# Edge positions counted in two chunks of columns, with the record scatter begun after the first

## What was changed

The block that counted positions and built the records ends after the offsets. The position loop moves into the block of the scatter, as `place_edges`. It runs twice, on columns 0 to 95 and on columns 96 to 391, each time over NB = 25 blocks instead of 26; the first pass stores the last value of each running sum in `carry`, from which the second pass goes on. The sum into `pos` is taken one turn later than the product, in its own buffer `prod`. After each pass the steps on `pos` run on those columns, and `s_ready` is raised; GpSimd waits for it ahead of columns 0 and 96. The record fields that don't depend on `pos` are written first. The clearing of `acc` moves from VectorE to GpSimd in the first block, the transfers of the block numbers move into the second block, ahead of the zero fills, and the normalization on VectorE comes after both passes.

```diff
--- before.py
+++ after.py
@@ -289,6 +289,9 @@
         s_tot = sem("s_tot")
         s_gb = sem("s_gb")
         s_gbd = sem("s_gbd")
+        s_zero = sem("s_zero")
+        s_zeroed = sem("s_zeroed")
+        s_ready = sem("s_ready")
         blk_i = sb("blk_i", [P, 2, J], I32)
         blk = sb("blk", [P, 2, J], F32)
         loc_i = sb("loc_i", [P, 2, J], I32)
@@ -297,6 +300,8 @@
         cnt = sb("cnt", [P, NK, 2], F32)
         bnum = sb("bnum", [P, NK], F32)
         scan = sb("scan", [P, 2, J], F32)
+        prod = sb("prod", [P, 2, J], F32)
+        carry = sb("carry", [P, 2, NB], F32)
         pos = sb("pos", [P, 2, J], F32)
         onesj = sb("onesj", [P, J], F32)
         gi = sb("gi", [P, 2, NK], I32)
@@ -320,12 +325,14 @@
         tot = ctx.enter_context(nc.psum_tensor(tagged(nc, "tot"), [P, NK * 2], F32))
         le = sb("le", [P, 2, G, NB], F32)
 
+        placed = Shared()
         with nc.Block() as block:
 
             @block.gpsimd
             def _(pool):
                 nc.gpsimd.iota(bnum[:, :], [[1, NK]], base=0, channel_multiplier=0,
                                allow_small_or_imprecise_dtypes=True).then_inc(s_cnt, 1)
+                nc.gpsimd.memset(k.acc[:, :, :], 0.0).then_inc(s_zero, 1)
 
             @block.vector
             def _(dve):
@@ -385,34 +392,8 @@
                 nc.vector.tensor_scalar(gbt_i[:, :, :], gbt_f[:, :, :], float(NB - 1), None, ALU.min).then_inc(s_gb, 1)
                 nc.vector.tensor_scalar(gb_i[:, 0:1], gb_f[:, 0:1], float(NB - 1), None, ALU.min).then_inc(s_gb, 1)
                 nc.vector.tensor_scalar(gb_i[:, 1:2], gb_f[:, 1:2], float(T), None, ALU.min).then_inc(s_gb, 1)
-                base = c.n
-                with dve.Fori(0, NK) as b:
-                    c = Chain(dve, s_chain, base + b * 4)
-                    m = pick(mask, b, slice(None), slice(None)).rearrange("p a k j -> p (a k) j")
-                    for n in range(2):
-                        c.mark(nc.vector.tensor_tensor_scan(scan[:, n, :], onesj[:, :],
-                                                            pick(mask, b, n, slice(None)).rearrange("p a j -> p (a j)"),
-                                                            offs[:, n, ds(b, 1)], ALU.mult, ALU.add))
-                    dve.wait_ge(s_chain, c.base + c.n)
-                    c.done(nc.vector.tensor_tensor(scan[:, :, :], scan[:, :, :], m, ALU.mult))
-                    c.done(nc.vector.tensor_tensor(pos[:, :, :], pos[:, :, :], scan[:, :, :], ALU.add))
-                c = Chain(dve, s_chain)
-                c.n = base + NK * 4
-
-                c.done(nc.vector.tensor_copy(pos_i[:, :, :], pos[:, :, :]))
-                c.mark(nc.vector.tensor_scalar(tile_i[:, :, :], pos_i[:, :, :], 7, None, ALU.arith_shift_right))
-                c.done(nc.vector.tensor_scalar(pos_i[:, :, :], pos_i[:, :, :], P - 1, None, ALU.bitwise_and))
-                c.done(nc.vector.tensor_scalar(pos[:, :, :], pos_i[:, :, :], float(TT), None, ALU.mult))
-                c.done(nc.vector.tensor_tensor(pos[:, :, :], pos[:, :, :], tile_i[:, :, :], ALU.add))
-                c.done(nc.vector.scalar_tensor_tensor(out=pos[:, :, :], in0=mask[:, NB, :, :], scalar=float(SPARE),
-                                                      in1=pos[:, :, :], op0=ALU.mult, op1=ALU.add))
-                for n, col in ((0, 5), (1, 3)):
-                    c.mark(nc.vector.tensor_scalar(R[:, :, col], pos[:, n, :], float(SPARE), None, ALU.min))
-                c.mark(nc.vector.tensor_scalar(R[:, :, 0], k.keys[:, 1, :], float(NP - 1), None, ALU.min))
-                c.mark(nc.vector.tensor_copy(R[:, :, 2].bitcast(F32), k.wts[:, :]))
-                c.mark(nc.vector.tensor_copy(R[:, :, 4].bitcast(F32), k.keys[:, 0, :]))
-                c.mark(nc.vector.tensor_copy(R[:, :, 1].bitcast(F32), loc[:, 0, :]))
                 dve.wait_ge(s_chain, c.n)
+                placed.n = c.n
 
             @block.tensor
             def _(pe):
@@ -420,6 +401,68 @@
                 c2 = cnt[:, :, :].rearrange("p b k -> p (b k)")
                 nc.tensor.matmul(pref[:, :], k.tri[:, :], c2, start=True, stop=True)
                 nc.tensor.matmul(tot[:, :], k.ones[:, 0:P], c2, start=True, stop=True).then_inc(s_tot, 1)
+
+        AHEAD = 8
+        BATCHES = J // AHEAD
+        CUT = 12 * AHEAD
+
+        def place_edges(dve):
+            V = nc.vector
+            c = Chain(dve, s_chain)
+            c.n = placed.n
+            c.mark(V.tensor_scalar(R[:, :, 0], k.keys[:, 1, :], float(NP - 1), None, ALU.min))
+            c.mark(V.tensor_copy(R[:, :, 2].bitcast(F32), k.wts[:, :]))
+            c.mark(V.tensor_copy(R[:, :, 4].bitcast(F32), k.keys[:, 0, :]))
+            c.mark(V.tensor_copy(R[:, :, 1].bitcast(F32), loc[:, 0, :]))
+            c.done(V.memset(prod[:, :, :], 0.0))
+            for lo, hi in ((0, CUT), (CUT, J)):
+                cols = slice(lo, hi)
+                first = lo == 0
+                start = c.n
+                each = 5 if first else 4
+                with dve.Fori(0, NB) as b:
+                    c = Chain(dve, s_chain, start + b * each)
+                    dve.wait_ge(s_chain, c.base)
+                    for n in range(2):
+                        at = offs[:, n, ds(b, 1)] if first else carry[:, n, ds(b, 1)]
+                        c.mark(V.tensor_tensor_scan(scan[:, n, cols], onesj[:, cols],
+                                                    pick(mask, b, n, cols).rearrange("p a j -> p (a j)"), at, ALU.mult, ALU.add))
+                    c.mark(V.tensor_tensor(pos[:, :, cols], pos[:, :, cols], prod[:, :, cols], ALU.add))
+                    dve.wait_ge(s_chain, c.base + c.n)
+                    c.mark(V.tensor_tensor(prod[:, :, cols], scan[:, :, cols],
+                                           pick(mask, b, slice(None), cols).rearrange("p a k j -> p (a k) j"), ALU.mult))
+                    if first:
+                        c.mark(V.tensor_copy(carry[:, :, ds(b, 1)], scan[:, :, CUT - 1:CUT]))
+                c = Chain(dve, s_chain)
+                c.n = start + NB * each
+                dve.wait_ge(s_chain, c.n)
+                c.done(V.tensor_tensor(pos[:, :, cols], pos[:, :, cols], prod[:, :, cols], ALU.add))
+                c.done(V.tensor_copy(pos_i[:, :, cols], pos[:, :, cols]))
+                c.mark(V.tensor_scalar(tile_i[:, :, cols], pos_i[:, :, cols], 7, None, ALU.arith_shift_right))
+                c.done(V.tensor_scalar(pos_i[:, :, cols], pos_i[:, :, cols], P - 1, None, ALU.bitwise_and))
+                c.done(V.tensor_scalar(pos[:, :, cols], pos_i[:, :, cols], float(TT), None, ALU.mult))
+                c.done(V.tensor_tensor(pos[:, :, cols], pos[:, :, cols], tile_i[:, :, cols], ALU.add))
+                c.done(V.scalar_tensor_tensor(out=pos[:, :, cols], in0=mask[:, NB, :, cols], scalar=float(SPARE),
+                                              in1=pos[:, :, cols], op0=ALU.mult, op1=ALU.add))
+                for n, col in ((0, 5), (1, 3)):
+                    c.mark(V.tensor_scalar(R[:, cols, col], pos[:, n, cols], float(SPARE), None, ALU.min))
+                dve.wait_ge(s_chain, c.n)
+                dve.sem_inc(s_ready, 1)
+
+        s_sent = [sem(f"s_sent{n}") for n in range(2)]
+        norm = Norm(nc, k, sb)
+        with nc.Block() as block:
+
+
+            @block.vector
+            def _(dve):
+                place_edges(dve)
+                dve.wait_ge(k.sems.x, 32)
+                norm.on_vector(dve)
+
+            @block.scalar
+            def _(act):
+                norm.on_scalar(act)
 
             @block.sync
             def _(sp):
@@ -431,29 +474,6 @@
                 for n in range(2):
                     sp.dma_start(k.gb[:, n, 2 * U:2 * U + P], k.gb_d[n, :, :].rearrange("g k -> k g")).then_inc(s_gbd, 16)
                     sp.dma_start(k.gbt[:, n, G:G + G * P], k.gbt_d[n, :, :].rearrange("p g -> (p g)").unsqueeze(0)).then_inc(s_gbd, 16)
-                sp.wait_ge(s_gbd, 112)
-
-        AHEAD = 8
-        BATCHES = J // AHEAD
-        s_sent = [sem(f"s_sent{n}") for n in range(2)]
-        norm = Norm(nc, k, sb)
-        s_zero = sem("s_zero")
-        s_zeroed = sem("s_zeroed")
-        with nc.Block() as block:
-
-
-            @block.vector
-            def _(dve):
-                nc.vector.memset(k.acc[:, :, :], 0.0).then_inc(s_zero, 1)
-                dve.wait_ge(k.sems.x, 32)
-                norm.on_vector(dve)
-
-            @block.scalar
-            def _(act):
-                norm.on_scalar(act)
-
-            @block.sync
-            def _(sp):
 
                 sp.wait_ge(s_zero, 1)
                 zeros = k.acc[:, :, :].rearrange("p b c -> p (b c)")
@@ -467,6 +487,7 @@
                 tables = (k.tab_bwd, k.tab_gc, k.tab_agnn, k.tab_gat)
                 for table in tables:
                     sp.dma_start(table[NP:NP + 1, :], zeros[0:1, 0:table.shape[1]]).then_inc(s_zeroed, 16)
+                sp.wait_ge(s_gbd, 112)
```

(2 more changed lines are left out.)

## The computation

```python
h = jnp.maximum(_layernorm(x, axis=-1), 0.0)
x = x + _L0_gnn_ref(h, edge_weight, edge_index)
...
# in _L0_gnn_ref
row, col = (edge_index[0], edge_index[1])
msg_fwd = w * x[col, :c_half]
x_fwd = jax.ops.segment_sum(msg_fwd, row, num_segments=n)
...
msg_bwd = w * x[row, c_half:]
x_bwd = jax.ops.segment_sum(msg_bwd, col, num_segments=n)
```

## The kernel as it stood

| | us |
|---|---|
| median of 3 runs | 8841.71 |
| lowest and highest run | 8836.67, 8851.09 |
| span of the profiled execution | 8859.7 |
| busy: PE, DVE, POOL | 5932.5, 5321.9, 5298.3 |
| marks, counts and offsets end, position loop begins | 60.0 |
| position loop ends, last steps on `pos` begin | 174.5 |
| first scatter of records | 182.5 |
| zero fills of DRAM issued from | 188.5 |
| last scatter of records begins | 696.1 |

### One profiled run, no edit

The page is one execution under the profiler, slowest core; times in us unless marked ns, Lnnn a source line. Parts: engine busy times, 40 slices in busy tenths (PEclk is TensorE's granted clock), DMA queues, the critical chain, the costliest instruction groups (busy, mean ns, idle before and its releaser), DMA issues. The chain is left out here.

```text
span 8859.7 us, 153164 instructions
## 1 busy us (share of the span) xinstructions
PE 5932.5 (67%) x33056; PEld 4768.7 (54%) x33057; DVE 5321.9 (60%) x15225; ACT 3001.1 (34%) x7461; POOL 5298.3 (60%) x5307
## 2 busy tenths in 40 slices
PE   0004445535539918887887888788488878887886
PEld 0003445523338816775775776677366656665664
DVE  8002346654442246666666666666588868886887
ACT  0001100000012214443443443444366646654664
POOL 1777777757721126665665666666277747765774
PEclk9997657767769959998998999899799989998998
DMA  2401123333409913344335335334333443343334
GB/s 80 145 2 41 52 69 102 102 77 103 98 30 345 371 50 103 98 92 90 97 96 86 98 97 85 99 97 94 54 96 93 91 73 93 93 82 81 93 93 69
DMA packets 597318, 865.53 MB, mean 98 GB/s; under 512 B 273715, under 2 KB 411445, under 8 KB 595806
## 3 DMA queue, kind: packets, MB, share of 16 engines
q0 software_dynamic: 233280, 595.84, 28.6%
q1 hardware_dynamic: 363934, 268.70, 10.1%
HBM read 740.80 MB, written 125.29 MB: 98 GB/s over the span
## 5 line engine op out<-in xcount | busy, mean ns | idle before, releaser
L1713 POOL DMA_INDIRECT hs<-tab_agnn,rec x1952 | 1891.4, 969 | 945.4 <-issue 533.9
L2156 POOL DMA_INDIRECT hs<-tab_gat,rec x1464 | 1588.3, 1085 | 661.4 <-issue 421.4
L1779 DVE CUSTOM_DVE_ANT_0 prod<-psG,hs 128x256 f32<-128x256 f32 x1952 | 834.2, 480 | 561.8 <-DMA hs<-tab_agnn,rec 392.7
L1842 PE MATMUL psG<-HN,ohT 128*128 x3904 | 1000.2, 399 | 42.7 <-DVE lg L1779 37.2
L1859 PE MATMUL psV<-hs,pr 128*128 128x258 f32 x3904 | 1010.3, 406 | 0.0
L2188 DVE TENSOR_REDUCE mt<-psL 128x2 f32<-128x1024 f32 x732 | 861.6, 1216 | 200.3 <-PE psL L2309 116.3
L1796 ACT ACTIVATE prT<-cand,mn 128x512 f32<-128x512 f32 x488 | 352.4, 722 | 1466.0 <-DVE mn L1739 1447.3
L1859 PEld LDWEIGHTS psV<-hs,pr 128*128 128x128 f32 x3904 | 756.9, 204 | 99.9
L1842 PEld LDWEIGHTS psG<-HN,ohT 128*128 128x128 f32 x3904 | 723.0, 196 | 152.3 <-DVE lg L1779 51.1
L2325 PE MATMUL psV<-msg,oh 128*128 128x260 f32 x2928 | 748.8, 401 | 1.6 <-DVE msg L2233 1.4
L752 PE MATMUL psT<-ident,oh 128*128 128x128 f32 x416 | 103.3, 396 | 906.7 <-DVE oh L717 906.7
(11 more groups left out here) (341 smaller groups left out, 12291.7 us busy)
## 6 DMA issues: line engine op xcount, KB each, us to landing
w<-in_L_gnn_w SPq DMA_DIRECT2D x224, 512.0 KB, 6.1
hs<-tab_agnn,rec POOLq DMA_INDIRECT x1952
fwd_d<-acc SPq DMA_DIRECT2D x10, 2730.0 KB
fw<-fwd_d SPq DMA_DIRECT2D x104, 260.0 KB, 2.8
hs<-tab_gat,rec POOLq DMA_INDIRECT x1464
rec<-rec_d SPq DMA_DIRECT2D x1166, 10.0 KB, 1.9
b<-in_L_gnn_b SPq DMA_DIRECT2D x113, 128.0 KB, 6.4
x<-xbuf SPq DMA_DIRECT2D x112, 128.0 KB, 6.0
```

What stands on the lines that cost most here:

```text
L1713: nc.gpsimd.indirect_dma_start(out=hs[:, j, g, :], out_offset=None, in_=k.tab_agnn, in_offset=bass.IndirectOffsetOnAxis(ap=rec[:, j, g, 0: ...
L1779: ins = V.tensor_tensor_reduce(prod[:, h2, g, :], psG[:, bank(j2, half), m, :], hs[:, j2, g, 0:D], hs[:, j2, g, D:D + 1], 0.0, ALU.mult, A ...
L1842: mm = nc.tensor.matmul(psG[:, bank(j1, half), m, :], ohT[:, j1 % 2, 2 * half + m, :], pick(HN, b, slice(None)).rearrange("p a c -> p (a c ...
L2156: nc.gpsimd.indirect_dma_start(out=hs[:, j, g, :], out_offset=None, in_=k.tab_gat, in_offset=bass.IndirectOffsetOnAxis(ap=rec[:, j, g, 0:1 ...
```

## Expected

The prediction took one chain to bound the kernel: VectorE's position counting, then 392 GpSimd scatters. With the first scatter 66 us earlier, 8841.7 less about 67 us gave 8775 us, range 8758 to 8792 us.

## Timing with the edit

Change in run time: -0.49%.

| | before | after |
|---|---|---|
| median, us | 8846.4 (4 runs, 8836.67 to 8863.8) | 8799.65 (4 runs, 8786.15 to 8817.84) |
| span of the profiled execution, us | 8859.7 | 8816.1 |
| first / last scatter of records begins, us | 182.5 / 696.1 | 112.2 / 632.2 |

The ratio is 0.9951, with a 95% interval of 0.9937 to 0.9965: the kernel is 47 us faster by the medians. The time forecast was 8775 us, and 8799.65 us lies above the stated range.

The account below looks back on a forecast made before the run.

Parts of the forecast that it names:

- forecast of 67 us: Whole kernel: 8841.7 us less about 67 us, giving 8775 us.
- this mechanism of the forecast: Scatter stage: GpSimd's 392 scatters at about 1.28 us set the time, so an earlier first scatter brings the rest forward.
- When the first scatter goes out: First chunk: 25 turns of about 1.95 us, 49 us, plus about 4 and 3 us; first scatter near 116 us.
- The scatter keeps its pace beside VectorE's loop: Scatters beside VectorE's second-chunk counting: they stay at about 1.28 us, as rows show beside the normalization.
- the opposite: VectorE's scans and the fills hold GpSimd back; 0.22 us more on all 392 scatters gives 8862 us; little chance.
- argued from the normalization: Ground for little chance of slower scatters: in the rows the scatter keeps its pace beside VectorE's normalization.
- The scatter's pauses for landed transfers stay as they are: Zero fills move from 188 us to about 72 us, still overlap the first scatters; few waits, now 11.0 us, about unchanged.
- All that comes later moves forward by as much: Rest of the program: comes forward as much as the first scatter, 66 us, if the second chunk is ready in time.

## Afterwards

### Why the forecast of 67 us came out as 47 us

**The main cause.** The kernel is faster because the scatter, one chain of 392 GpSimd instructions at 1.28 us that sets the time up to 700 us, begins 70.3 us earlier (112.2 us instead of 182.5 us), beside the counting of the other columns. With one chunk of all 392 columns and the rest of the change kept, the first scatter began at 176.7 us, the last one 47.9 us later than with two chunks, and the kernel took 0.9982 of the time before instead of 0.9949 in the same series. The direction and this mechanism of the forecast were right. Its sum was too large by 20 us: by 3 us up to the last scatter, where several errors nearly cancel, and the rest behind it, mostly in graph attention.

**When the first scatter goes out: right, a little cautious.** Forecast was 116 us, measured 112.2 us. The 25 turns of the first chunk took 41 us where the forecast had 49 us: a turn takes 1.65 us, not 1.95 us, since the sum into `pos` is issued while the scans run and the gap at the loop's end fell from 0.45 to 0.20 us, though its two scans take 0.73 us, not 0.63 us. The clearing of `acc` on GpSimd, not in the forecast's sum at all, took 4.2 us of this back: VectorE's shift of the keys beside it took 4.68 us instead of 0.49 us. That the error came out at 4 us only is in part luck.

**The scatter keeps its pace beside VectorE's loop: wrong.** The forecast named the opposite and gave it little chance. Some 50 of the 392 scatters became longer, up to 1.45 us, 16.3 us in all. With the ones of the scans moved to PSUM the scatters beside scans fell to 0.97 us and the last one began 9.9 us earlier; with the zero fills held back they stayed at 1.45 us. So beside the scans it is VectorE's second SBUF operand that holds GpSimd back, not the traffic of the fills; for the sums and products, whose operands were left in SBUF and beside which scatters of 1.15 to 1.5 us remained, the same cause is argued only. The Trainium skill, SBUF — State Buffer, section "Who interferes with whom", says that a VectorE instruction with two SBUF inputs contends with a GpSimd instruction that reads SBUF, and that the one which comes second waits; the trace agrees that the scatter waits, with scatters that end 0.04 to 0.06 us after the VectorE work beside them, but only a late part of it does: 1.45 us is far less than the 1.39 us that are left of the scans plus a whole 0.97 us. The forecast had argued from the normalization, beside which the scatter keeps 0.97 us. That could not carry the argument, as the normalization is made of reductions and of operations with one large operand.

**The scatter's pauses for landed transfers stay as they are: wrong, in the helpful direction.** With the zero fills of DRAM begun 113 us earlier, the 11.0 us of pauses went to none; with the fills held back they were 12.1 us. Longer scatters and fewer pauses nearly cancel: the stretch from first to last scatter grew by 6.4 us only. The last scatter began 63.9 us earlier, within 3 us of the 67 us forecast; that it came so near is luck, as three terms were off by 4 to 16 us each.

**All that comes later moves forward by as much: this is the step that failed.** The forecast took over the lead at the first scatter in full, and a loss in later code that the change doesn't touch stood at nothing in its sum. The lead lasts up to graph attention, whose first gather came 69.3 us earlier. Its three layers then took 26.5 us longer in sum (738 to 739 us each instead of 729 to 731 us), with not a line of them changed. Most of that comes from where VectorE's later instructions stand in the program: the change puts 25 more ahead of them. The kernel before, given 22 tiny instructions in idle time of VectorE, had layers of 734 to 737 us and became 27.8 us slower (1.0031, 1.0021 to 1.0040). The changed kernel, given 42, had layers of 731 us again and was 53.3 us faster than the kernel before, where the plain one had been 42.6 us faster in its repeat (with intervals that overlap). With a single chunk, the tiles of the changed kernel in the same places and only 3 VectorE instructions more ahead, the layers kept 729 to 731 us. With 27 us off 64 us one gets 37 us; measured were 47 and 43 us, and the interval of the first, about 31 to 56 us, holds it.

How the place does it is only partly shown. Nearly all of the loss in a layer is the small `t<-t`: 8.2 us of 8.8 us in the second layer of the changed kernel, 6.7 us of 7.6 us in that of the kernel before with 22 instructions more. In that layer it took about 0.4 us instead of 0.17 us in 27 to 33 of 118 instances in the kernels with slow layers, and in none to 6 in those with fast ones. It waits for GpSimd: in all eight traces, each `t<-t` that began 0.54 to 0.75 us into a gather of 0.95 us ended within 0.01 us of the gather's end, and those that began 0.51 us into one took 0.17 us. Of the 366 in the three layers, 10 began in that stretch in the kernel before, 21 with a single chunk and 28 with 42 instructions more, but 79 in the kernel before with 22 more and 131 in the changed kernel. The gathers in turn became shorter (1.09 to 1.01 us on average in the second layer).

Short pauses, of about 0.1 us between two records of VectorE and in part hidden behind a running instruction, move with the place of the code. Counted in records of the trace from the start of the loop's turn of 184, they stand at 52 and 180 in the changed kernel, at 54 and 182 in the kernel before with 22 more, at 10 and 138 in the changed kernel with 42 more (42 earlier than in the plain one), and at 76 in the kernel before. Where a turn has two, they lie 128 records apart, so they look like pauses in the supply of instructions. As such they don't set the length of a layer: two of 0.12 us in each of some 18 turns are worth some 4 us of the 9 us, and the kernel with 42 more has a pause of 0.11 us in full view, with layers of 731 us. That a pause in the right place shifts the two engines against each other by the few hundredths of a us that make `t<-t` wait is argued and not shown. The 42 had been chosen for a pattern that repeats every 64 instructions; the pauses repeat every 128, so that this number brought the fast layers back was in part luck, and which other numbers would is open. About 10 us of the 64 us don't appear in the time of the kernel with 42 instructions more either; attention by angle alone varied by 15 us among the profiles, so this is left open.

### What to carry to other kernels

Starting a long chain of GpSimd transfers early pays nearly its full lead, but price what VectorE does beside it by its operands: two from SBUF, or a clearing on GpSimd beside a one-operand VectorE operation, make one engine wait for the other. When code is added ahead of a long loop bound by small instructions, compare the length of that loop in both traces although it is unchanged: here the change cost 9 us in each of three layers, and 22 idle instructions alone cost 4 to 8 us in each. A few idle instructions put ahead of it are a cheap test of whether a loss comes from the place of the code; try several numbers, as not every number need show it.

### What the runs showed of the hardware

- An indirect store by GpSimd takes 0.97 us alone, 1.45 us when it begins under two scans of 296 columns with both operands in SBUF, and 0.97 us when one operand of the scans is in PSUM.
- A VectorE shift of 784 integers, 0.49 us alone, took 4.68 us when it came 1.25 us after the start of a 5.52 us clearing on GpSimd; the VectorE clearings just before it, beside the same GpSimd instruction, kept their 0.39 and 0.71 us. The Trainium skill, SBUF — State Buffer, section "Who interferes with whom", lists `tensor_scalar` among the operations that can take the ports shared with GpSimd and wait for them; the trace agrees with its 4.68 us.
- A VectorE `tensor_scalar` on 16 columns, 0.17 us alone, took until the end of a gather of GpSimd (0.95 us long) whenever it began 0.54 to 0.75 us into it, 131 times of 366 in the changed kernel and 10 times in the kernel before; begun 0.51 us in, it took 0.17 us.
- VectorE pauses of about 0.1 us stood 128 records of the trace apart, and 42 VectorE instructions put ahead moved them 42 records forward in the loop's turn (from 52 and 180 to 10 and 138).
- Twenty-two VectorE instructions that cost no time of their own changed a kernel of 8836 us by 27.8 us.
